# Cross attention on one core: the order of turning, bank lending and values in TensorE's unit loop

## The diff under test

In a side unit the turn of the probabilities stands ahead of the lending of bank 6, and the values of unit n-3 are left out of it; they are made in the next unit, behind its scores and ahead of its turn, where the wait for DVE's read of the lent bank now stands too. Units that are neither a side unit nor behind one keep their order.

```diff
                 if n < SEEN:
                     scores(n)
-                side = sixth_bank_at(n)
+                side, last_side = sixth_bank_at(n), sixth_bank_at(n - 1) if n else None
+                if last_side:
+                    if last_side[0] == "values":
+                        pe.wait_ge(xv_ready, (last_side[1] + 1) * TB)
+                    else:
+                        pe.wait_ge(x_normed, 1 + last_side[1] * TB + last_side[2] + 1)
+                    values(n - 4)
+                if 2 <= n < SEEN + 2:
+                    turn(n - 2)
                 if side:
                     pe.wait_ge(x_o_read, n - 3)
                     if side[0] == "values":
                         project_v(side[1])
                     else:
                         turn_back(*side[1:])
-                if 2 <= n < SEEN + 2:
-                    turn(n - 2)
-                if side and side[0] == "values":
-                    pe.wait_ge(xv_ready, (side[1] + 1) * TB)
-                elif side:
-                    pe.wait_ge(x_normed, 1 + side[1] * TB + side[2] + 1)
-                if n >= 3:
+                elif n >= 3:
                     values(n - 3)
                 if b < B - 1:
```

## The program it belongs to

```python
def _L1_xattn_ref(x, cond, mask, wq, bq, wk, bk, wv, bv, wo, bo):
    ...
    q = _w8a8_linear(x, wq, bq).reshape(B, N, H, D).transpose(0, 2, 1, 3)
    k = (cond @ wk.T + bk).reshape(B, L, H, D).transpose(0, 2, 1, 3)
    v = (cond @ wv.T + bv).reshape(B, L, H, D).transpose(0, 2, 1, 3)
    scores = jnp.einsum('bhnd,bhld->bhnl', q, k) * inv_sqrt_d + mask[:, None]
    attn = jax.nn.softmax(scores, axis=-1)
    o = jnp.einsum('bhnl,bhld->bhnd', attn, v)
    o = o.transpose(0, 2, 1, 3).reshape(B, N, C)
    return _w8a8_linear(o, wo, bo)
```

## The kernel as it stood

| what | before |
|---|---|
| time, median of 3 runs (lowest to highest) | 761.84 us (760.54 to 762.69) |
| the profiled execution: its time, its span | 759.6 us, 757.4 us |
| busy of the span: PE, DVE, ACT, POOL | 81%, 73%, 59%, 62% |
| busy from 190 to 205 us (15 us): PE, DVE, ACT | 13.18, 12.77, 14.62 us |
| granted TensorE clock from 190 to 205 us | 1.00 |

### Profiler output for the unedited kernel

The page is one execution under the profiler, slowest core; times in us unless marked ns, Lnnn a source line. Parts: engine busy times, 40 slices in busy tenths (PEclk is TensorE's granted clock), DMA queues, the critical chain, the costliest instruction groups (busy, mean ns, idle before and its releaser), DMA issues.

```text
span 757.4 us, 16230 instructions
## 1 busy us (share of the span) xinstructions
PE 610.5 (81%) x5410; PEld 420.5 (56%) x5410; DVE 549.4 (73%) x1881; ACT 447.7 (59%) x1232; POOL 470.0 (62%) x453
## 2 busy tenths in 40 slices
PE   0247997478988778799799889999997799999970
PEld 0014665255666554467577667677785356666640
DVE  5999758867878898877588658778875845555545
ACT  4923633057888854667566655876782537767640
POOL 1050755268879773598688859867743257777750
PEclk9867998787999999999999999999999899999995
DMA  9600040335465250025222512241242823333427
GB/s 307 210 1 1 29 138 1 98 125 168 145 191 168 86 200 11 15 53 76 70 42 45 105 22 44 49 78 29 57 175 95 340 67 103 108 109 106 106 84 277
DMA packets 80401, 78.27 MB, mean 103 GB/s; under 512 B 49152, under 2 KB 70528, under 8 KB 79680
## 3 DMA queue, kind: packets, MB, share of 16 engines
q1 hardware_dynamic: 74720, 62.43, 28.4%
q0 software_dynamic: 4512, 12.71, 5.5%
q10 hardware_dynamic: 1088, 2.10, 0.8%
HBM read 47.66 MB, written 18.55 MB: 87 GB/s over the span
## 4 chain that ended last, share of the span: by engine, by line
PE 45%; DVE 18%; POOL 13%; ACT 11%; issue 9%; DMA 3%; SPq 0%; ACTq 0%; DVEq 0%; POOLq 0%
PE ps L2270 8%; PE ps L1941 6%; PE ps L2170 4%; PE ps L2153 4%; PE ps L2293 4%; ACT arena L1036 4%; POOL arena L894 3%; ACT arena L1120 3%; PE ps L2186 3%; POOL arena L888 2%; PE ps L1906 2%; DVE arena L1521 2%; PE ps L1996 2%; PE ps L1865 2%; POOL arena L821 1%
## 5 line engine op out<-in xcount | busy, mean ns | idle before, releaser
L894 POOL TENSOR_TENSOR arena<-arena,tiny 128x512 f32<-128x512 f32 x64 | 95.3, 1489 | 59.3 <-DVE tiny L1631 59.2
L1120 ACT ACTIVATE arena<-arena,tiny 128x128 f32<-128x128 f32 (+1 forms) x256 | 112.5, 442 | 0.4
L1619 DVE CUSTOM_DVE_ANT_0 arena<-ps,causal 128x128 f32<-128x128 f32 (+1 forms) x256 | 75.9, 353 | 15.0 <-issue 15.0
L2270 PE MATMUL ps<-arena 128*128 (+1 forms) x282 | 68.7, 380 | 1.1 <-DVE arena L1779 0.5
L1941 PE MATMUL ps<-arena,xt_hi 128*128 128x512 f16 x192 | 58.1, 385 | 8.6 <-ACT arena L1080 6.3
L929 POOL DMA_INDIRECT arena<-h_store,arena x47 | 45.8, 974 | 30.2 <-DVE arena L1758 16.2
L1627 DVE COPY arena<-ps 128x512 f32<-128x512 f32 x64 | 44.2, 691 | 27.4 <-PE ps L2153 24.5
L2170 PE MATMUL ps<-arena 128*64 128x128 f32 x768 | 56.2, 281 | 9.0 <-DVE arena L1635 5.3
L1772 DVE SCALAR_TENSOR_TENSOR ps<-ps,arena 128x256 f32<-128x256 f32 x47 | 20.3, 433 | 54.2 <-ACT arena L1184 54.2
L935 POOL DMA_INDIRECT y_store<-arena x47 | 46.4, 988 | 19.3 <-issue 12.2
L1036 ACT ACTIVATE arena<-arena 128x256 f32<-128x256 f32 x128 | 54.5, 502 | 3.0 <-DVE arena L1521 2.7
(11 more groups left out here) (307 smaller groups left out, 1707.1 us busy)
## 6 DMA issues: line engine op xcount, KB each, us to landing
e_store<-arena SPq DMA_DIRECT2D x13, 768.0 KB, 4.3
arena<-e_store SPq DMA_DIRECT2D x13, 768.0 KB, 9.4
work<-w_dram SPq DMA_DIRECT2D x30, 256.0 KB, 4.7
xn<-w_dram SPq DMA_DIRECT2D x18, 256.0 KB, 4.7
arena<-w_gate_up_t_dram SPq DMA_DIRECT2D x2, 1024.0 KB, 9.0
arena<-wq_dram SPq DMA_DIRECT2D x2, 1024.0 KB, 7.4
arena<-wo_dram SPq DMA_DIRECT2D x2, 1024.0 KB, 5.5
arena<-y_store SPq DMA_DIRECT2D x4, 512.0 KB, 8.8
```

What stands on the lines that cost most here:

```text
L894: nc.gpsimd.tensor_tensor(p, p, arec[:, u % 4, :].unsqueeze(2).broadcast_to([P, GH, L]), ALU.mult)\
L1120: nc.scalar.activation(p, p, ACT.Exp, bias=anm[:, u % 4, h:h + 1], scale=-1.0, accum_out=asum[:, u % 4, h:h + 1]).then_inc(a_exp, 1)
L1619: last = nc.vector.tensor_tensor_reduce(ap_[u % 4][:, h, 0:L], head_scores(u, h), causal[:, S - L:S], 1.0, 3.4e38, ALU.add, ALU.min, anm[: ...
L2270: last = mm(ps[:, 2 + i % 2, :], xg[:, i % 2, x_half * KB + k, :], weights(hidden_weights(slot, w_half, k), i), start=(n == 0), stop=(n == 5))
```

## Measured

New time over old: 1.0057, so slower.

With the change the kernel took 764.66 us (median of 10 runs, 763.32 to 770.42) against 761.04 us before (758.30 to 766.47): 1.0057 times as long, 95% interval 1.0033 to 1.0080. It became slower by more than the measurement is uncertain. The profiled execution after took 764.18 us, its span is 762.1 us.

The account below looks back on a forecast made before the run. No engine owned the stage; the chain from scores to scores through the projection set the pace. Batches two and three +1.35 us each, one +0.5, four -0.7: +2.5, taken as +1.9, giving 763.7 us, range 759.0 to 767.0.

Parts of the forecast that it names:

- 0.6 off its own sum: Over the whole stage: the terms summed to +2.5 us, but +1.9 was taken, for slack the prediction did not see.
- ACT's wait for the turn (14.5 us) is not on the path: In side units: ACT goes on about 1.3 us sooner, but the next scores follow the projection and do not depend on that.
- The late values lengthen the next unit by 0.6 us: In the unit behind a side unit, which PE fills without a hole: the values moved there lengthen it by about 0.6 us.
- ACT's gain is handed back: One unit behind a side unit: its own turn, for which ACT then waits, comes 0.6 us later.
- None of these moves: In a side unit: projection, DVE operation at 220.90, turning back at 219.57 and ACT's read of bank 6 keep their times.
- 0.45 was forecast for each: Batches two and three, three side units each: 0.45 us net lost for each side unit, +1.35 us a batch.
- Batch one: too small: Batch one, with one side unit: a loss of 0.5 us.
- the scores can follow the turning back at once: -0.7: Batch four, which projects nothing: scores need not wait for a projection, so 0.7 us is gained.

## Looking back

### Why the prediction was right, and where its sum was wrong

The change made the kernel slower, 764.66 us against 761.04, by 3.6 us by the medians and 0.57% by the ratio (0.33% to 0.80%). The prediction had 763.7 us, 1.9 above the 761.84 that it started from, in a range of 759.0 to 767.0 that holds the time. Its main mechanism, the cost of the late values, is right; wrong are its lengths of the side units and, outright, the stage's end. That the number came near is in part luck: for batches one to three it forecast 3.2 us and the trace shows 2.9, because errors of both signs cancel; it took 0.6 off its own sum for no row that it names; and the loss at the end, 2.5 us, is not in it.

The main cause has two parts. A unit is one round of the loop (4 heads by 128 tokens), a side unit one in which bank 6 is lent out. In batches one to three the change lengthens the 26 units from the first touched one to batch four's first bank lending by 2.9 us in the trace: 2.1 of it because the values stand in a unit that TensorE fills without a hole, 0.7 because in batch one's side unit the early turn holds up the value projection. In batch four it gives 1.0 us back, but at the stage's end (from the last scores to DVE's first addition of the output projection) DVE's short operations then stand behind long GpSimd operations: 2.0 us more there, and 0.5 behind it, after TensorE's clock had fallen. The sum is 4.4 us. In timed runs the change in batches one to three alone took 764.45 us against 761.77 (ratio 1.0031, 1.0010 to 1.0052), and in batch four alone 765.37 (1.0055, 1.0032 to 1.0077).

- **ACT's wait for the turn (14.5 us) is not on the path: right.** With the turn moved ahead and nothing else changed, the wait fell to 6.4 us and the kernel took 762.33 us against 761.77, ratio 0.9996 (0.9969 to 1.0023).
- **The late values lengthen the next unit by 0.6 us: right, and the main cost in the units.** It takes 3.32 us instead of 2.72. With the values moved alone the kernel took 763.39 us against 761.77 (ratio 1.0025, 1.0000 to 1.0049), with the unit lengths of the whole change to within 0.01 us in batch two. ACT's gain is handed back there as forecast, but in another wait: ACT waits 1.20 us for these values, not for the turn.
- **"None of these moves": the step that failed in batches two and three.** In a side unit the prediction took the chain from the scores to ACT's read of bank 6, the turning back to tokens, DVE's normalisation and the projection for the next batch as fixed, and the values as standing in its shadow. But before, DVE's last operation ended at 221.37 us and the projection started at 221.63, behind the values. After, ACT's read comes 0.84 us behind the scores instead of 1.36, DVE's own mask operations now end last, and the projection starts 3.16 us behind the scores instead of 3.73. Batch two's third side unit takes 3.92 us instead of 4.50. In that batch the three side units, each with the unit behind it, lose 0.40, 0.34 and 0.03 us, where 0.45 was forecast for each. So a batch of three loses 0.76 and 0.80 us, where 1.35 was forecast.
- **Batch one: too small.** It lost 1.3 us instead of 0.5. In its side unit no earlier values have to be read out, so TensorE had no hole there, and the turn moved ahead only delayed the value projection: 4.89 us instead of 4.16. With the turn alone moved ahead that unit took 5.00, with the values alone moved 4.15.
- **Batch four, "the scores can follow the turning back at once: -0.7": right for the units, and the step that failed outright is that it took the stage's end as unchanged.** The units gained 0.96 us, but the end lost 2.0 and the stretch behind it 0.5. The 128x4 operations of DVE that take 0.17 us when free took 1.09 and 1.40, as each ended 0.02 us behind a GpSimd operation of 1.47 us; before, only one was held, and took 0.84. DVE's copy of the turned probabilities behind them came late, TensorE stood still for 3.01 us instead of 0.96, and its granted clock fell from 1.00 to 0.50, which is the lower of its two levels, 1.2 GHz. Two movements made the meeting: by the starts, DVE came 0.84 us earlier behind the scores of batch four's first side unit (11.26 us instead of 12.10), and GpSimd 0.85 us later (10.86 instead of 10.01), having waited 1.08 us for a load. By an estimate from these rows it is the second that cost: with DVE's movement alone the second short operation would have been held until 12.94 us behind those scores, while it ended at 13.15 before and at 13.79 after. The load was issued no later (3.78 us behind those scores, 3.87 before), but GpSimd's operation started 7.08 us behind the issue and not 6.14; why the load took longer is not shown.

With GpSimd's two operations left out, the end of the whole change shrank from 18.35 to 15.66 us, that of the kernel before from 16.35 to 15.42, so that the two differ by 0.24 us there instead of 2.00. Part of this is that GpSimd's next operations come earlier too: in the kernel before, the two short DVE operations took as long as with them. In the timed runs these two kernels took 763.60 and 759.81 us; their distance of 3.8 us is above the 2.1 that their traces sum to, within what the intervals leave open, and no smaller than the 3.6 with the operations. In their profiled executions 2.4 us of the distance lie ahead of the first touched unit, where nothing differs. The share of the meeting in the timed loss is therefore known only roughly.

The Trainium skill, SBUF — State Buffer, section "SBUF: two separate sides", says that GpSimd and a VectorE operation in a two-port mode, or with two SBUF inputs against a GpSimd operation that reads SBUF, share a pair of ports as an exclusive lock, and that whichever starts second is blocked for the other's whole instruction. The trace agrees on the blocking: the two DVE operations ended at 277.42 and 278.86 us, the GpSimd ones at 277.40 and 278.84. Which mode the DVE operations ran in, no trace here shows.

### What to carry to other kernels

An engine's long wait is worth nothing until the chain from one round's first operation to the next one's is seen to pass through it: taking 8.1 us off ACT's 14.5 us of waiting did not move the time. Work that stands in the shadow of another engine's chain is free there and costs its full length in a round that its engine fills without a hole. Where a stage ends in short DVE operations on the path, look up what GpSimd runs beside them: here 0.96 us gained ahead of them were lost again, and more, in waiting for GpSimd.

### What the runs showed of the hardware

A DVE operation on 128x4 values (a multiplication) took 0.17 us alone and up to 1.40 us beside a GpSimd operation on 128x1536 values; beside GpSimd operations on 128x256 values, which take 0.67 us each, an operation of the same size took 0.57 and 0.59 in two kernels. The reciprocal of 128x4 values took 0.17 us in the kernel before too, where it started 0.05 us behind such a GpSimd operation.

After TensorE had stood still for 3.0 us its granted clock was 0.50, in two kernels; holes of 0.96 and 1.14 us at the same place were not followed by slower matmuls. A long hole is not the only way there: with the change in batches one to three alone the clock fell to 0.50 at some 299 us behind holes of 0.92 and 1.00 us, which the kernel before has at the same operations with the clock at 1.00. How long the clock stayed low differed: at 284 to 286 us in the whole change it was 0.76 again, with the change in batch four alone it was 0.50 for some 8 us.
